# A post-norm attention and FFN layer: FFN weights copied in one transfer and checked after the maxima, seven PSUM banks for the last scores, maxima split on GpSimd

## The chip, the cores and the metric

The kernel runs on one core of a Trainium2 chip. Times are device microseconds from the start to the end of one execution. A profiled execution also has a span, from its first instruction to its last.

## The reference

One transformer layer on x of 4096 tokens by 256 channels, all in float32:

```
qkv = x @ W_attn + b_attn                  # 16 heads of 16 channels
att = softmax(q k^T / 4 + slope_h * (alibi + causal))
x   = layernorm(x + (att v) @ W_proj + b_proj)
h   = silu(x w1^T * s1) * (x w2^T * s2)    # 256 -> 1024
h   = gelu(h h1^T * t1)                    # 1024 -> 1024
h   = gelu(h h2^T * t2)                    # 1024 -> 1024
out = layernorm(x + h w3^T * s5)           # 1024 -> 256
```

## The kernel before

Three stages follow each other, each a block of five instruction streams (one per engine) which all have to end before the next block starts.

**project** writes q and k (each split into a high and a low part, `parts`) and v with columns of ones (`v_ones`) to DRAM.

**attention** takes the heads in four groups `g` of four. A group has eight blocks `tb` of 512 queries; block `k = 8 g + tb` has `4 (tb + 1)` steps, one for each 128 keys, so there are 32 blocks and 576 steps. In a step TensorE computes four scores (line 446) into three PSUM banks `score_psum`, ScalarE takes the exponential of each (line 520), GpSimd zeroes the future in steps on the diagonal (line 600), and TensorE weighs the values two steps later (line 463). The row maxima have to be known before a block's scores, since their negatives are two rows of `Qs`. They are computed ahead as entries of a ring: TensorE writes an entry (line 427, on the diagonal also masks, line 430) into one of four banks `max_psum`, and VectorE reduces it (line 542). After a block's last entry VectorE takes the block's negated maxima (line 548) and splits them in a high and a low part (lines 552 and 554). Five entries later a "turn" entry transposes them on TensorE (line 414), VectorE copies them out (line 536), and GpSimd sends them into `Qs` (line 593). The function `plan` writes the order of all of this out by hand: about four ring entries lie among the four scores of a step. TensorE's turn waits for `neg_ready` and, like every entry, for `ring_free`, the entry four before it being reduced.

Meanwhile SyncE loads the next group's q, k and v between blocks, and brings the FFN weights over: `ffn_w` has 22 chunks of 128 x 1024 floats (512 KB each). In block k, chunk k - 2 is loaded into `w_stage` and chunk k - 3 is stored from there to `ffn_w_copy` in DRAM. VectorE ORs each chunk into `seen_bits` (line 561), in the block after its load, at the block's fourth step, among its reductions:

```python
m = NT * g + tb - CHUNK_AT - 1
if s == SUB - 1 and 0 <= m < CHUNKS:
    see_chunk(m)
```

At its end SyncE loads `w_proj`, biases, scales, the first six chunks (`w_early`, line 397) and the attention output of the first 512 tokens (`load_rows`, line 621); VectorE divides by the sums (lines 629 and 631). The low bits that were seen choose, at run time, between two forms of the FFN's matmuls.

**ffn** then runs over eight blocks of 512 tokens. It begins with line 784 (projection) and loads the other 16 chunks (`w_late`) at its start.

Of the kernel before, what the change touches and what calls it, by code (L numbers as in the profile page):

```python
# [28 lines left out]
TB = 512  # L29
DMA = 16  # L30
# [14 lines left out]
BEYOND_F32R = 0xFFF  # L45

# [165 lines left out]
def plan(NT, SUB, G):  # L212
# [5 lines left out]

    LEAD = 4
# [42 lines left out]
    return steps, first_step, ring, ring_at  # L262


def attention(nc, dram, T, C, H, F, shared):
# [7 lines left out]
    steps, first_step, ring, ring_at = plan(NT, SUB, G)  # L273
    NSTEP, NRING, NTB = len(steps), len(ring), G * NT
    RINGS = 4
    SLOTS = 3
# [4 lines left out]
    with ExitStack() as ctx:  # L281
# [20 lines left out]

        max_psum = ps("max_psum", [P, RINGS, TB], F32)
        score_psum = ps("score_psum", [P, SLOTS, TB], F32)
# [7 lines left out]
        small_done = sem("small_done")  # L312
# [11 lines left out]
        chunk_loaded = sem("chunk_loaded")  # L324
        chunk_stored = sem("chunk_stored")
# [3 lines left out]
        CHUNKS = dram["ffn_w"].shape[0]  # L329
        CHUNK_AT = 2  # L330
        assert CHUNK_AT + CHUNKS + 1 < NTB

# [26 lines left out]
        def _(sp):  # L359
# [7 lines left out]
            for g in range(G):  # L367
                for c in range(NT):
                    k = NT * g + c
                    if c == NT - 1 and g + 1 < G:  # L370
                        for vc in range(NT):
                            sp.wait_ge(pv_done, first_step[k] + SUB * (vc + 1) + PSLOTS // 4)
                            load_v(sp, g + 1, vc)
                    sp.wait_ge(scores_ready, 4 * first_step[k + 1])
                    if g + 1 < G:
                        load_q(sp, g + 1, c)
                    if c == NT - 1 and g + 2 < G:
                        for kc in range(NT):
                            load_k(sp, g + 2, kc)
                    m = k - CHUNK_AT - 1  # L380
                    if 0 <= m < CHUNKS:
                        sp.wait_ge(chunk_loaded, DMA * m + DMA)
                        sp.dma_start(dram["ffn_w_copy"][m], w_stage[:, m % 2]).then_inc(chunk_stored, DMA)
                    m = k - CHUNK_AT
                    if 0 <= m < CHUNKS:
                        if m >= 2:
                            sp.wait_ge(seen_step, m)
                            sp.wait_ge(chunk_stored, DMA * (m - 1))
                        sp.dma_start(w_stage[:, m % 2], dram["ffn_w"][m]).then_inc(chunk_loaded, DMA)

            sp.dma_start(shared.w_proj[:], dram["w_proj"].rearrange("(k p) n -> p k n", p=P)).then_inc(shared.early_loaded, DMA)
            for rows, name in ((shared.b_proj, "b_proj"), (shared.s5, "s5")):
                sp.dma_start(rows[:], dram[name].rearrange("p (a c) -> p a c", a=2)).then_inc(shared.early_loaded, DMA)
            sp.dma_start(shared.scales[:], dram["scales"]).then_inc(shared.early_loaded, DMA)
            sp.wait_ge(chunk_stored, DMA * CHUNKS)
            w_early = shared.w_early
            sp.dma_start(w_early[:], dram["ffn_w_copy"][0:w_early.shape[1]].rearrange("n p f -> p n f")
                         ).then_inc(shared.early_loaded, DMA)
# [3 lines left out]

        @block.tensor
        def _(pe):
# [3 lines left out]
            def ring_entry(r):  # L408
# [3 lines left out]
                if kind == "turn":  # L412
                    pe.wait_ge(neg_ready, what + 1)
                    nc.tensor.transpose(max_psum[0:32, r % RINGS, 0:P],
                                        neg_parts[:, what % NT].rearrange("p h a x -> p (h a x)").bitcast(F32), ident[:]
                                        ).then_inc(ring_ready, 1)
                    return
# [718 lines left out]
```

## Time and profile before

| | |
|---|---|
| median of 3 runs | 2496.49 us (2490.86 to 2498.46) |
| profiled execution: time, span | 2495.03 us, 2492.9 us |
| busy: TensorE, VectorE, ScalarE, GpSimd | 2315.0, 1734.8, 1451.7, 150.0 us |
| line 542, VectorE maxima | 2176 reductions, 1308.3 us busy |
| line 520, ScalarE exponentials | 2304, 1121.6 us busy |
| line 561, VectorE sees a chunk | 22, 26.8 us busy, 59.9 us idle before them |
| mean granted TensorE clock | 0.941 |

Busy times overlap between engines, so they do not add up to the span; what counts in a stretch is the engine that the others wait for there. The clock is a share of full speed: 1.00 is 2.4 GHz and 0.50 is 1.2 GHz.

### The profile page before, as it was taken

Reading aid. Unit: us, or ns where it says so; the run is one execution under the profiler, and the core shown is the slowest. Engines: PE = TensorE matmul, PEld = TensorE weight load, DVE = VectorE, ACT = ScalarE, POOL = GpSimd, SP = SyncE. Lnnn points to the kernel's source line nnn. Section 1 sums busy time; section 2 is a strip of 40 time slices with the busy share of each in tenths; the row PEclk is TensorE's granted clock in tenths of the full one; section 3 lists DMA queues with packets and bytes.
Section 4 is the critical chain, followed back from the end, with each engine's and each line's share of the span. In section 5 each row is a group of like instructions: output and inputs, shape, how many; then the busy total and the mean of one; then the engine's idle time right before and its main releaser. Section 6 shows DMA issues by size and latency. Waiting matters only on the chain. (4 is left out here: it accounts for less than half of the span.)

```text
span 2492.9 us, 37081 instructions
## 1 busy us (share of the span) xinstructions
PE 2315.0 (93%) x13794; PEld 1282.0 (51%) x13794; DVE 1734.8 (70%) x2967; ACT 1451.7 (58%) x2820; POOL 150.0 (6%) x229
## 2 busy tenths in 40 slices
PE   8699999995999997799999999998599999999998
PEld 4444434442444443344344444432488888888886
DVE  3399999794999996799999899920445435534542
ACT  3336666573777775578777777867234433433342
POOL 0010000000000010000000100000000000000000
PEclk9769999796999999899999999979799999999999
DMA  8851100004100012210011100001501000001000
GB/s 272 286 156 41 29 29 29 29 27 116 57 29 29 29 44 72 84 57 29 29 34 27 50 10 5 6 5 53 201 26 33 9 25 34 8 25 34 8 9 9
DMA packets 81776, 130.07 MB, mean 52 GB/s; under 512 B 12480, under 2 KB 37824, under 8 KB 81616
## 3 DMA queue, kind: packets, MB, share of 16 engines
q1 hardware_dynamic: 73824, 115.01, 14.9%
q10 hardware_dynamic: 4608, 8.39, 0.9%
q0 software_dynamic: 3200, 4.75, 0.7%
q8 instruction: 90, 1.47, 0.2%
q14 instruction: 54, 0.44, 0.1%
HBM read 78.27 MB, written 50.40 MB: 52 GB/s over the span
## 5 line engine op out<-in xcount | busy, mean ns | idle before, releaser
L520 ACT ACTIVATE probs<-score_psum 128x512 f32<-128x512 f32 (+3 forms) x2304 | 1121.6, 567 | 501.6 <-PE score_psum L446 495.5
L542 DVE TENSOR_REDUCE chunk_max<-max_psum 128x1 f32<-128x512 f32 (+3 forms) x2176 | 1308.3, 667 | 109.7 <-PE max_psum L430 55.5
L427 PE MATMUL max_psum<-Ks,Qs 52*128 52x512 f32 (+3 forms) x2304 | 800.8, 440 | 87.3 <-DVE chunk_max L542 61.9
L446 PE MATMUL score_psum<-Qs,Ks 54*128 54x512 f32 (+3 forms) x2304 | 853.4, 456 | 4.9 <-ACT probs L520 4.2
L446 PEld LDWEIGHTS score_psum<-Qs,Ks 54*128 54x128 f32 x2304 | 390.9, 192 | 607.0 <-ACT probs L520 554.3
L463 PE MATMUL y_psum<-probs,Vs 128*32 128x512 f32 (+3 forms) x4608 | 600.2, 594 | 4.7 <-POOL probs L600 4.7
L427 PEld LDWEIGHTS max_psum<-Ks,Qs 52*128 52x128 f32 x2304 | 396.6, 195 | 167.1 <-DVE chunk_max L542 131.1
L826 PE MATMUL hid_psum<-hid_hi,w_late 128*128 128x512 f32 x1024 | 406.5, 397 | 0.0
L826 PE MATMUL hid_psum<-hid_lo,w_late 128*128 128x512 f32 x1024 | 404.5, 395 | 0.0
L974 DVE TENSOR_TENSOR hid_lo<-full_f,hid_hi 128x512 fp32r<-128x512 f32 x192 | 134.8, 702 | 270.9 <-ACT hid_hi L894 269.9
L892 ACT ACTIVATE full_f<-hid_psum,scales 128x512 f32<-128x512 f32 x128 | 88.2, 689 | 311.6 <-PE hid_psum L826 287.1
L826 PEld LDWEIGHTS hid_psum<-hid_hi,w_late 128*128 128x128 f32 x1024 | 192.3, 188 | 46.3
L826 PEld LDWEIGHTS hid_psum<-hid_lo,w_late 128*128 128x128 f32 x1024 | 192.3, 188 | 46.3
L463 PEld LDWEIGHTS y_psum<-probs,Vs 128*32 128x32 f32 x4608 | 92.4, 110 | 161.4 <-issue 108.6
L629 DVE RECIPROCAL sums<-sums 128x512 f32<-128x512 f32 x16 | 53.5, 3346 | 119.6 <-DMA sums<-yT_dram 119.6
L430 PE MATMUL max_psum<-mask_cols,mask_rows 64*128 64x128 bf16 (+1 forms) x1024 | 121.8, 218 | 0.0
L600 POOL TENSOR_SCALAR_AFFINE_SELECT probs<-probs 128x512 f32<-128x512 f32 x128 | 80.8, 634 | 624.7 <-ACT probs L520 624.6
L981 DVE SCALAR_TENSOR_TENSOR full_f<-hid_psum,scales,gate 128x512 f32<-128x512 f32 x64 | 47.5, 750 | 98.8 <-ACT gate L882 67.3
L811 PE MATMUL hid_psum<-x1T_hi,w_early 128*128 128x512 f32 x256 | 102.9, 402 | 4.0 <-DVE x1T_lo L967 2.1
L811 PE MATMUL hid_psum<-x1T_lo,w_early 128*128 128x512 f32 x256 | 102.3, 400 | 0.0
L593 POOL DMA_DIRECT2D Qs<-neg_rows x64 | 36.1, 569 | 917.2 <-DVE neg_rows L536 857.1
L894 ACT ACTIVATE hid_hi<-hid_psum,scales 128x512 fp32r<-128x512 f32 x128 | 87.2, 681 | 0.0
(63 smaller groups left out, 1022.2 us busy)
## 6 DMA issues: line engine op xcount, KB each, us to landing
parts_dram<-parts SPq DMA_DIRECT2D x32, 512.0 KB, 6.8
Qs<-parts_dram SPq DMA_DIRECT2D x192, 64.0 KB
Ks<-parts_dram SPq DMA_DIRECT2D x192, 64.0 KB, 2.5
w_stage<-ffn_w_dram SPq DMA_DIRECT2D x22, 512.0 KB, 5.4
ffn_w_copy_dram<-w_stage SPq DMA_DIRECT2D x22, 512.0 KB, 3.1
v_ones_dram<-v_ones SPq DMA_DIRECT2D x32, 256.0 KB, 5.5
Vs<-v_ones_dram SPq DMA_DIRECT2D x32, 256.0 KB, 2.8
yT_dram<-acc ACTq DMA_DIRECT2D x32, 256.0 KB, 4.0
```

The costliest lines, as they stand in the source:

```text
L427: mm = nc.tensor.matmul(max_psum[:, r % RINGS, at:at + w], Qs[rows, tb, slot, u * P:(u + 1) * P], Ks[rows, g % 2, c, slot, 0:w], start=Tru ...
L430: mm = nc.tensor.matmul(max_psum[:, r % RINGS, at + w - P + HALF * part:at + w], mask_rows[all_rows, part], mask_cols[all_rows, part, HALF ...
L446: nc.tensor.matmul(score_psum[:, e % SLOTS, 0:TB - skip], Ks[rows, g % 2, s // SUB, slot, (s % SUB) * P:(s % SUB + 1) * P], Qs[rows, tb, s ...
L463: mm = nc.tensor.matmul(y_psum[32 * j:32 * j + 32, skip:TB], Vs[:, s, j, :], probs[:, (4 * n + j) % PSLOTS, 0:TB - skip], start=s == 0, st ...
L520: nc.scalar.activation(probs[:, e % PSLOTS, 0:TB - skip], score_psum[:, e % SLOTS, 0:TB - skip], ACT.Exp).then_inc(exp_done, 1)
L542: nc.vector.reduce_max(chunk_max[:, tb, half, slots[0]:slots[-1] + 1, u, c], max_psum[:, r % RINGS].rearrange("p (s k) -> p s k", s=len(sl ...
L600: nc.gpsimd.affine_select(probs[:, first:first + 4, 0:P], probs[:, first:first + 4, 0:P], pattern=[[0, 4], [1, P]], compare_op=ALU.is_ge, ...
L811: mm = nc.tensor.matmul(hid_psum[:, (2 * m + t) % RING], weights(w[:, k, m * P:(m + 1) * P]), part, start=(k, c) == (0, 0), stop=(k, c) == ...
L826: mm = nc.tensor.matmul(hid_psum[:, m % RING], weights(w[:, k, m * P:(m + 1) * P]), part, start=(k, c) == (0, 0), stop=(k, c) == (KF - 1, 1))
L892: nc.scalar.activation(full[:, m % RING], hid_psum[:, m % RING], ACT.Gelu, scale=scales[:, 2 + lay, m:m + 1])
L894: nc.scalar.activation(hid_hi[:, 1 - lay, m], hid_psum[:, m % RING], ACT.Gelu, scale=scales[:, 2 + lay, m:m + 1]).then_inc(hi_ready, 1)
L974: nc.vector.tensor_sub(hid_lo[:, lay % 2, m], full[:, m % RING], hid_hi[:, lay % 2, m].bitcast(F32)).then_inc(lo_ready, 1)
```

## The change

FFN weights: SyncE copies all 22 chunks from DRAM to DRAM in one transfer at the end of group 0. At the end of group 2 it loads `w_proj`, the biases, the scales, `w_early` and eight more chunks (`w3`); these eight go into the half of `Ks` that group 2 has used. VectorE ORs nothing during the maxima. After the last of them it ORs `w_early` and `w3` where they lie, and the last eight chunks through `w_stage`. `load_rows(0)` is issued as soon as block 30's scores are out. The k of group g + 1 is loaded block by block during group g, together with its q. Scores: `max_psum` and `score_psum` are one tile `psum` of seven banks, and once no ring entry is left, the scores go round all seven. Negated maxima: the cast and the subtraction that split them are GpSimd's, in the place of the program where the block's last entry stands.

```diff
+    alone = 4 * max(n for n, ranges in enumerate(ring_at) if any(len(q) for q in ranges)) + 4
+    bank, before = [], []
+    for e in range(4 * len(steps)):
+        if e < alone + RINGS + SLOTS:
+            before.append(e - SLOTS if e < alone else e - RINGS - SLOTS)
...
+        else:
+            before.append(e - RINGS - SLOTS)
+            bank.append(bank[before[e]])
...
-                pe.wait_ge(exp_done, e + 1)
+                if before[e] is None:
+                    pe.wait_ge(ring_free, NRING + 1 + bank_turn(e))
+                else:
+                    pe.wait_ge(exp_done, before[e] + 1 + SLOTS)
...
+                if 1 <= g < G - 1 and c < NT - 1:
+                    load_k(sp, g + 1, c)
+                    if c == NT - 2:
+                        load_k(sp, g + 1, NT - 1)
+                if k == NT - 1:
+                    sp.dma_start(dram["ffn_w_copy"], dram["ffn_w"]).then_inc(w_copied, DMA)
+                if k == NT * (G - 1) - 1:
+                    sp.wait_ge(w_copied, DMA)
...
+                    for m in range(KF):
+                        sp.dma_start(w3[:, m], dram["ffn_w_copy"][EARLY + m]).then_inc(shared.w3_loaded, DMA)
...
-                    nc.vector.tensor_copy(neg_parts[:, tb, :, 0], whole).then_inc(small_done, 1)
-                    dve.wait_ge(small_done, small + 2)
-                    nc.vector.tensor_sub(neg_parts[:, tb, :, 1], whole, neg_parts[:, tb, :, 0].bitcast(F32)
-                                         ).then_inc(neg_ready, 1)
...
-                m = NT * g + tb - CHUNK_AT - 1
-                if s == SUB - 1 and 0 <= m < CHUNKS:
-                    see_chunk(m)
-
+
+            dve.wait_ge(shared.early_loaded, EARLY_DMAS * DMA)
+            for m in range(EARLY):
+                see(m, shared.w_early[:, m])
+            dve.wait_ge(shared.w3_loaded, KF * DMA)
+            for m in range(KF):
+                see(EARLY + m, w3[:, m])
+            for m in range(KF):
+                dve.wait_ge(chunk_loaded[m % 2], DMA * (m // 2 + 1))
+                see(EARLY + KF + m, w_stage[:, m % 2])
...
+            def split_max(g, tb):
+
+                k = NT * g + tb
+                pool.wait_ge(neg_done, k + 1)
+                whole = neg_max[:, tb].rearrange("p h s u -> p h (s u)")
+                nc.gpsimd.tensor_copy(neg_parts[:, tb, :, 0], whole).then_inc(neg_split, 1)
+                pool.wait_ge(neg_split, k + 1)
+                nc.gpsimd.tensor_sub(neg_parts[:, tb, :, 1], whole, neg_parts[:, tb, :, 0].bitcast(F32)
+                                     ).then_inc(neg_ready, 1)
```

SyncE, end of group 0. `Vs` is the next group's v, `Ks` with `parts_dram` its k; the pair of `Qs` rows stands twice for a block, once per half of the rows. Before:

```order
L353 DMA Vs<-v_ones_dram 128x512 x8
L338 DMA Qs<-alibi_q_rows_dram 4x2x512
L342 DMA Qs<-parts_dram 16x2x512 x3
L349 DMA Ks<-parts_dram 16x2x512 x48
L383 DMA ffn_w_copy_dram<-w_stage 128x1024
L389 DMA w_stage<-ffn_w_dram 128x1024
```

The same place after the change, to the end of the next block:

```order
L370 DMA Vs<-v_ones_dram 128x512 x8
L355 DMA Qs<-alibi_q_rows_dram 4x2x512
L359 DMA Qs<-parts_dram 16x2x512 x3
L398 DMA ffn_w_copy_dram<-ffn_w_dram 176x16384
L366 DMA Ks<-parts_dram 16x2x512 x6
```

The 48 loads of k that stood ahead of the chunk's transfers are gone from this place; the copy, as 176 rows of 64 KB, stands there, and six loads of k come a block later.

SyncE, end of attention and start of the FFN. `yT` and `sums` are `load_rows`. Before:

```order
L391 DMA w_proj<-w_proj_dram 128x2x256
L393 DMA b_proj<-b_proj_dram 128x512
L393 DMA s<-s_dram 128x512
L394 DMA scales<-scales_dram 128x32
L397 DMA w_early<-ffn_w_copy_dram 128x6x1024
L621 DMA yT<-yT_dram 64x1x512
L621 DMA sums<-yT_dram 64x1x512
L728 DMA x<-x_dram 128x4x256
L737 DMA w_late<-ffn_w_copy_dram 128x1024 x16
```

After, from the end of group 2 on (the biases and scales between the first two rows are left out):

```order
L401 DMA w_proj<-w_proj_dram 128x2x256
L406 DMA w_early<-ffn_w_copy_dram 128x6x1024
L409 DMA Ks<-ffn_w_copy_dram 128x1024 x8
L653 DMA yT<-yT_dram 64x1x512
L653 DMA sums<-yT_dram 64x1x512
L416 DMA w_stage<-ffn_w_copy_dram 128x1024 x8
L758 DMA x<-x_dram 128x4x256
L766 DMA Ks<-ffn_w_copy_dram 128x1024 x8
```

The loads that stood behind the last scores stand eight blocks earlier, and of the 16 loads at the FFN's start eight are left.

VectorE, around the maxima of a block in group 0. Before:

```order
L561 TENSOR_TENSOR seen_bits<-seen_bits,w_stage 128x1024
L542 TENSOR_REDUCE chunk_max<-max_psum 128x1 x4
L548 TENSOR_REDUCE neg_max<-chunk_max 128x16
L552 CAST neg_parts<-neg_max 128x2x8
L554 TENSOR_TENSOR neg_parts<-neg_max,neg_parts 128x2x8
L536 CAST neg_rows<-max_psum 32x128
```

GpSimd at such a place after the change:

```order
L611 DMA Qs<-neg_rows 2x8x128 x2
L627 CAST neg_parts<-neg_max 128x2x8
L629 TENSOR_TENSOR neg_parts<-neg_max,neg_parts 128x2x8
L611 DMA Qs<-neg_rows 2x8x128 x2
L618 AFFINE_SELECT probs<-probs 128x4x128 x4
```

The cast and the subtraction went from VectorE's queue to GpSimd's, between the sending of one block's maxima and that of the next, in one queue with the select of the diagonal steps.

## Rows read from the trace of the kernel before

**Rows 1.** Stretches: engines' busy us, granted clock, DMA share, GB/s.

```profile
113.00:1637.00 1524.00, 1434.08 (x9803) 628.65 (x9803) 1354.57 (x2328) 1062.56 (x2183) 110.85 (x183) 0.93 0.15 44
1637.00:1667.00 30.00, 29.37 (x112) 9.14 (x116) 1.35 (x2) 17.40 (x39) 3.45 (x6) 0.50 0.03 10
1667.00:1729.00 62.00, 59.44 (x316) 17.60 (x312) 0.00 (x0) 53.06 (x103) 0.00 (x0) 1.00 0.00 1
1766.00:1787.00 21.00, 11.67 (x36) 9.22 (x37) 7.45 (x23) 3.06 (x4) 2.17 (x3) 0.66 0.93 364
```

**Rows 2.** Waits: whole span, then three stretches at group ends (total, times, longest us).

```profile
DVE seen_bits L561 <- DMA w_stage<-ffn_w_dram: 59.9, 3, 28.9
...
PE max_psum L427 <- DVE chunk_max L542: 26.9, 2, 26.7
...
PE max_psum L427 <- DVE chunk_max L542: 28.1, 2, 27.9
...
PE max_psum L427 <- DVE chunk_max L542: 3.7, 2, 3.5
```

**Rows 3.** VectorE's timeline: negated maxima of groups 2 and 3, one chunk seen.

```profile
1113.20 0.25 DVE L548 TENSOR_REDUCE neg_max<-chunk_max 128x16 f32<-128x96 f32 x1
...
1158.52 1.21 DVE L561 TENSOR_TENSOR seen_bits<-seen_bits,w_stage 128x1024 int32<-128x1024 int32 x1
...
1266.81 0.29 DVE L548 TENSOR_REDUCE neg_max<-chunk_max 128x16 f32<-128x128 f32 x1
...
1482.73 0.25 DVE L548 TENSOR_REDUCE neg_max<-chunk_max 128x16 f32<-128x96 f32 x1
...
1634.67 0.29 DVE L548 TENSOR_REDUCE neg_max<-chunk_max 128x16 f32<-128x128 f32 x1
```

**Rows 4.** Timeline of one turn in group 3 (start, us; idle before in brackets).

```profile
1552.94 0.27 DVE L548 TENSOR_REDUCE neg_max<-chunk_max 128x16 f32<-128x112 f32 x1
...
1553.24 0.17 DVE L552 CAST neg_parts<-neg_max 128x16 fp32r<-128x16 f32 x1
1553.45 0.17 DVE L554 TENSOR_TENSOR neg_parts<-neg_max,neg_parts 128x16 fp32r<-128x16 f32 x1
1553.54 2.48 DVE L542 TENSOR_REDUCE chunk_max<-max_psum 128x1 f32<-128x512 f32 x4
...
1554.28 0.28 PE L414 MATMUL max_psum<-ident_f,neg_parts 128*32 128x128 f32 x1 [0.79 <-DVE chunk_max L542]
```

**Rows 5.** Groups of GpSimd's own operations (busy us, mean ns, idle before).

```profile
L755 POOL TENSOR_TENSOR rstd<-var_eps,minus_half 128x4 f32<-128x4 f32 x16 | 18.9, 1182 | 693.1 <-DVE var_eps L926 693.1
L762 POOL COPY x_kept<-x 128x1024 f32<-128x1024 f32 x8 | 8.3, 1036 | 1.6 <-DVE x L932 1.6
...
L749 POOL MEMSET minus_half<- 128x4 f32 x1 | 0.1, 101 | 31.4 <-POOLq L281 31.4
```

**Rows 6.** Timeline from attention's last matmuls to the FFN's first.

```profile
1735.01 0.43 PE L463 MATMUL y_psum<-probs,Vs 128*32 128x128 f32 x8 [0.52 <-POOL probs L600]
...
1735.50 0.60 ACT L509 ACTIVATE acc<-y_psum 128x512 f32<-128x512 f32 x1 [1.25 <-PE y_psum L463]
1735.77 0.43 SPq L397 DMA_DIRECT2D w_early<-ffn_w_copy_dram  x1
...
1765.37 0.69 DVE L631 TENSOR_TENSOR yT<-yT,sums 128x512 f32<-128x512 f32 x1
...
1766.57 5.38 PE L784 MATMUL row_psum<-w_proj,yT 128*128 128x256 f32 x16 [31.13 <-PEq L281]
```

**Rows 7.** Timeline of ScalarE in the last scores, two steps per row.

```profile
1671.48 4.21 ACT L520 ACTIVATE probs<-score_psum 128x512 f32<-128x512 f32 x8 [0.54 <-PE score_psum L446]
...
1676.24 4.21 ACT L520 ACTIVATE probs<-score_psum 128x512 f32<-128x512 f32 x8 [0.55 <-PE score_psum L446]
```

**Rows 8.** Stores of the attention output: landing of all 32, two issues in group 3.

```profile
DMA to landing us min/median/max: 2.0/4.0/7.3
...
1371.87 0.37 ACTq L511 DMA_DIRECT2D yT_dram<-acc  x1
...
1403.09 0.64 ACT L509 ACTIVATE acc<-y_psum 128x512 f32<-128x512 f32 x1
```

More of the change, by code:

```diff
@@ L29 @@
 TB = 512
+RINGS = 4
+SLOTS = 3
 DMA = 16
@@ L261, in plan @@
     assert r == len(ring)
-    return steps, first_step, ring, ring_at
+    alone = 4 * max(n for n, ranges in enumerate(ring_at) if any(len(q) for q in ranges)) + 4
[3 more added lines that the diff above has]
+            before.append(e - SLOTS if e < alone else e - RINGS - SLOTS)
+            bank.append(RINGS + e % SLOTS if e < alone else (len(ring) - alone + e) % RINGS if e < alone + RINGS
+                        else RINGS + (e - RINGS) % SLOTS)
+        else:
+            before.append(e - RINGS - SLOTS)
+            bank.append(bank[before[e]])
+    for e in range(alone, alone + RINGS):
+        before[e] = None
+    return steps, first_step, ring, ring_at, bank, before
 def attention(nc, dram, T, C, H, F, shared):
@@ L272, in attention @@
     ROWS = QK_ROWS + 2
-    steps, first_step, ring, ring_at = plan(NT, SUB, G)
+    steps, first_step, ring, ring_at, bank, before = plan(NT, SUB, G)
     NSTEP, NRING, NTB = len(steps), len(ring), G * NT
-    RINGS = 4
-    SLOTS = 3
     PSLOTS = 12
@@ L311, in attention @@
         ring_free = sem("ring_free")
-        small_done = sem("small_done")
+        neg_done = sem("neg_done")
+        neg_split = sem("neg_split")
         neg_ready = sem("neg_ready")
@@ L365, in _ @@
                 load_k(sp, 1, c)
[L367 to L396, printed above, removed]
@@ L400, in _ @@
             sp.wait_ge(y_stored[0], DMA * (NT * (G - 1) // 2 + 1) + 1)
             load_rows(sp, dram, shared, 0)
+            for m in range(KF):
+                if m >= 2:
+                    sp.wait_ge(seen_step, EARLY + KF + m)
+                sp.dma_start(w_stage[:, m % 2], dram["ffn_w_copy"][EARLY + KF + m]
+                             ).then_inc(chunk_loaded[m % 2], DMA)
         @block.tensor
@@ L437, in maxima, with bank_turn @@
                     ring_entry(r)
+            def bank_turn(e):
+                return e - before.index(None)
             def score(n, j):
@@ L602, in hide_future @@
                                         channel_multiplier=-1).then_inc(masked, 1)
+            def split_max(g, tb):
[6 more added lines that the diff above has]
+                                     ).then_inc(neg_ready, 1)
             for n in range(NSTEP):
+                g, tb, s = steps[n]
                 for entries in ring_at[n]:
                     for r in entries:
-                        if ring[r][0] == "turn":
-                            send_max(ring[r][1])
-                if steps[n][2] >= SUB * steps[n][1]:
+                        kind, what = ring[r]
+                        if kind == "turn":
+                            send_max(what)
+                        elif what[-1]:
+                            split_max(what[0], what[1])
+                if s >= SUB * tb:
                     hide_future(n)
@@ L734, in _ @@
             load(0, True)
-            for lay, loaded in enumerate((w3_loaded, w4_loaded)):
-                for k in range(KF):
-                    sp.dma_start(w_late[:, KF * lay + k], dram["ffn_w_copy"][3 * KC + KF * lay + k]
-                                 ).then_inc(loaded, DMA)
+            for k in range(KF):
+                sp.dma_start(w4[:, k], dram["ffn_w_copy"][3 * KC + KF + k]).then_inc(w4_loaded, DMA)
             load(1, False)
@@ L1052, in build @@
         shared.alibi_copied = sem("alibi_copied")
-        with nc.sbuf_tensor("Ks", [P, 2, NT, 2, TB], F32R) as Ks, nc.sbuf_tensor("mask_rows", [P, 2, P], BF16) as mask_rows, \
+        shared.w3_loaded = sem("w3_loaded")
+        shared.Ks = sb("Ks", [P, 2, NT, 2, TB], F32R)
+        shared.w3, shared.w4 = (shared.Ks[:, p].bitcast(F32).rearrange("p n s t -> p (n s t)").rearrange("p (k f) -> p k f", f=F)
+                                for p in range(2))
+        with nc.sbuf_tensor("mask_rows", [P, 2, P], BF16) as mask_rows, \
                 nc.sbuf_tensor("mask_cols", [P, 2, P], BF16) as mask_cols, \
                 nc.sbuf_tensor("seen_bits", [P, F], I32) as seen_bits:
-            shared.Ks = Ks
             shared.mask_rows = mask_rows
```

65 lines of the change are left out of this document (37 added, 28 removed).

## The prediction

> **What bounds the kernel now.** I began with the busy time by stretches. From 113 to 1637 us, the maxima, VectorE is busy 1354.6 of 1524 us; from there to 1735 it does nothing for the scores, the clock is at 0.50 for 30 us and then at 1.00 for 62, and ScalarE has 53.1 of those 62 us [rows 1]. So attention has two regimes: VectorE leads while maxima are computed, ScalarE or TensorE afterwards. The FFN keeps TensorE full and is hardly touched. Next I read the list of waits for what VectorE itself waits for. Its largest entry in attention is 59.9 us in 3 waits for `w_stage`, and in the same three stretches TensorE stands still for 26.7, 27.9 and 3.5 us, released by VectorE [rows 2]: VectorE, held by a DMA, holds the ring, the ring holds TensorE, TensorE holds ScalarE. These stretches are the group ends; the order of SyncE shows why: 48 loads of k stand ahead of the chunk that VectorE wants ten microseconds later. Last I read the timeline where the blocks meet: TensorE idles 31.1 us between its last weighing and the first projection, while SyncE, which issued the 3 MB of `w_early` only at 1735.77, loads and VectorE divides [rows 6].
>
> **The change part by part.** The sum is made against the profiled execution's 2495.0 us; the median of the runs is 1.5 us above it.
>
> *The three waits.* No chunk is awaited during the maxima any more. What they cost is what TensorE lost, not what VectorE lost, since the ring's four banks are still used up as VectorE stops: the three longest, 26.7 + 27.9 + 3.5 = 58.1 us [rows 2]. Could something else be late at these places? q and k of group g + 1 are now loaded block by block during group g, and the plan has maxima at most 36 steps ahead of the scores. From the end of block (g, c) to block (g + 1, c) are 144 - 4 (c + 1) steps, at least 112; less the 36, 76 steps remain, at some 2.4 us. I take nothing for late loads.
>
> *The 22 ORs.* Each is 1.21 us [rows 3]. The trace has a comparison of its own for what one is worth: groups 2 and 3 run the same plan, but between their negated maxima of blocks 6 and 8 (the 96- and the 128-wide reduction) group 2 has two ORs and group 3 none. The distances are 1266.81 - 1113.20 = 153.61 and 1634.67 - 1482.73 = 151.94 us [rows 3]: 1.67 us for two, 0.84 each, 70% of the operation. 22 x 0.84 = 18.5 us. Bounds: all of it, 26.7, and half, 13. The same ORs now come after the maxima, where VectorE has nothing else. That cover is some 98 us, from 1637 to 1735. Behind it stand 22 x 1.2 = 27 us of ORs, of which the last eight wait for loads, and two divisions of about 4 us each; the loads of `w_stage` start once block 30's scores are out, about 20 us into the cover. I put the end of this chain 20 to 30 us before the last scores. If the cover went, each late microsecond would count in full.
>
> *The split of the maxima.* VectorE loses two operations of 0.17 us; from the cast's start to the next reduction it is 1553.54 - 1553.24 = 0.30 us [rows 4]. At the same 70%, 32 x 0.30 x 0.7 = 6.7 us of gain, if the turn does not come later. Now the turn starts 1.07 us after the negated maxima are there (1552.94 + 0.27 to 1554.28), waiting for one more reduction to clear its bank [rows 4]. After the change that reduction ends 0.30 sooner, so GpSimd has some 0.8 us for hand-over, cast and subtraction of 16 elements without any loss. No row shows these. GpSimd's copy of 1024 elements takes 1.04 us, a memset 0.10, and its power on 4 elements 1.18 [rows 5]. From the copy and the memset 0.1 to 0.2 us each, about 0.7 with the hand-overs: no loss. From the power row 2 x 1.18 plus hand-overs, 2.7 us, 1.6 later than now: 32 x 1.6 = 51 us lost. I take the first, since these two are a copy and a plain two-input operation and not a power. The Trainium skill (GPSIMD Engine Reference, section Engine selection) speaks against the move: elementwise work belongs on VectorE, GpSimd being about twice as slow with two inputs. By that, as an estimate from this page, cast and subtraction take 0.2 to 0.4 us each, which still about fits the 0.8; this term would then be some 4 us instead of 6.7.
>
> The split also stands ahead of the select of diagonal steps in GpSimd's queue. There the select, and the weighing that waits for it, can be up to about 1 us late; by the order this concerns some seven blocks whose last entry falls in a diagonal step, and I take 2 us lost (0 to 7).
>
> *The FFN boundary.* Everything that the first projection needs is there beforehand. What stays on the path is the copy of the last sums, its store, and the end of the block: the copy ends at 1736.10, a store lands after 4.0 us (2.0 to 7.3) [rows 8], and now the projection starts 0.5 us after the block's last operation (1766.06 to 1766.57) [rows 6]. 1736.1 + 4.0 + 0.5 = 1740.6 instead of 1766.6: 26 us gained (22 to 28).
>
> *Seven banks.* In the stretch at full clock ScalarE computes 8 exponentials in 4.21 us and then waits 0.54 for a score: a period of 1676.24 - 1671.48 = 4.76 [rows 7]. With four more banks TensorE can be seven scores ahead, so I take ScalarE as full: 62 / 4.76 x 0.54 = 7.0 us. In the 30 us at 0.50 TensorE is busy 29.4 [rows 1], and banks give it nothing unless the clock comes back sooner; at most half of these steps' excess, some 7 us. I take 0 (0 to 7).
>
> *The copy.* 22 x 512 KB = 11.5 MB on one queue, at the 364 GB/s of a full stretch [rows 1] 32 us, and if reading and writing share that rate, 63. Later loads on that queue have the 76 steps found above, over 180 us. But the store of block 7's output starts at about the same time; ScalarE needs its buffer two blocks later, as between 1371.87 and 1403.09, 31 us less the 4 us stall in it, 27 [rows 8]. If the store shares the engines fairly it lands in time; if it waits for the whole copy ScalarE stands for 5 to 36 us. I take 4.
>
> Sum: 58.1 + 18.5 + 6.7 - 2 + 26 + 7 - 4 = 110, and 2495 - 110 = **2385 us**.
>
> **The rivals.**
> - *The clock stays up* (faster). TensorE idles 0.79 us at a turn [rows 4], and its mean clock in the maxima is 0.93 [rows 1]. Without the long stalls, with quicker turns and more banks, part of the missing 0.07 comes back. Only part of it was ever on the path, VectorE leading. A quarter of 1524 x 0.07 is 27 us: about 2358.
> - *The copy holds a store.* The longest landing, 7.3 us, shows that stores do suffer under other traffic, against 4.0 [rows 8]; that even 7.3 is far from 27 speaks against. Price 24 us more: about 2409. The Trainium skill (DMA: Bandwidth & Descriptors, section Queues, rings and completion order) says that a DMA engine takes turns between queues by whole packets; with rows of 64 KB in the copy, a store of many small packets would by that be held for most of the copy. No row before shows such traffic.
> - *TensorE leads, not VectorE.* Then the ORs and the split give nothing, as TensorE's wait for masks and scores takes their place: 25 us less, 2410. The 0.84 us of the comparison speaks against.
> - *GpSimd is slow at the split*, as its power: 2385 + 51 + 7, about 2440.
> - *The low bits come too late.* If the chain of ORs, loads and divisions ends after the last store, the boundary keeps part of its 31 us: about 2400. The change would then not do at the boundary what it says.
> - *Slower.* The split waits in GpSimd's queue behind a select that waits for exponentials, TensorE waits for the split, and the exponentials wait for TensorE: a delay of a step or two at each turn. It decides from 110 / 32 = 3.4 us per turn on, over a step of 2.4 us; at 4 us the time is 2495 - 110 + 128 = 2513. Against it: only the last entries in diagonal steps have a select ahead of them.
>
> **How the numbers follow.** Forecast, within 15 us of 2385: 0.50. Clock 0.14, copy 0.11, TensorE 0.10, low bits late 0.04, GpSimd slow 0.08, slower 0.03. The time is the forecast's, 2385. From 2350 to 2413 the range holds the clock, copy and TensorE cases and leaves out the slow GpSimd, the slower case and some of the clock's far end, about 2 in 10. A change under 0.3%, 7 us, cannot be told from none here; no case ends there but by chance. Faster 0.96, same 0.01, slower 0.03.
>
> **What would show each step.** No VectorE wait for `w_stage` during the maxima and no TensorE wait over 5 us at the group ends. Distances between negated maxima in groups 1 and 2 like those of group 3, all some 0.2 us shorter. GpSimd's cast and subtraction at 0.1 to 0.3 us each, and the turn at most 1.1 us after the negated maxima. TensorE's idle before the first projection about 5 us; ScalarE without idle in the last scores at full clock. Wrong I would be by a GpSimd operation of 1 us, a wait of ScalarE for a store early in group 1, or a low clock through stretches that now have a full one.

## The result, and the profile after

The changed kernel took 2356.8 us (median of 4 runs, 2349.7 to 2359.2) against 2497.5 us before: a ratio of 0.9437, 95% interval [0.941, 0.9464], 141 us less. That lies in the range, but not within 15 us of 2385: the direction and the largest terms came as worked out, and the sum was some 30 us too small. Five later runs of the same kernel took 2350.1 us (ratio 0.9412 [0.9398, 0.9427]); this repeat is the measure for the experiments. It stands at the very edge of the range, whose low end, 2350, was set for the rival of the clock and not for the sum.

Both programs can be cut at the same four instants: the first and last negated maxima, the last copy of sums and the first projection. In us of the profiled executions:

| stretch | before | after | repeat | gain forecast | gain, repeat |
|---|---|---|---|---|---|
| up to the first negated maxima | 123.5 | 126.4 | 127.0 | 0 | -3.5 |
| to the last negated maxima | 1511.2 | 1420.2 | 1410.8 | 77.3 | 100.4 |
| to the end of the last copy of sums | 101.4 | 79.0 | 79.0 | 7 | 22.4 |
| to the first projection | 30.5 | 4.6 | 4.6 | 26 | 25.9 |
| the FFN | 726.3 | 727.4 | 727.6 | 0 | -1.3 |

The first row varies from 123.5 to 127.6 us over the profiles of all kernels here, so its 3.5 us cannot be told from none. The gains in the second and third rows are too large for the forecast, and both have the clock in them. The changed kernel's busy time by stretches, in the columns of [rows 1] (TensorE, its weight loads, VectorE, ScalarE and GpSimd, each with its number of operations, then granted clock, DMA share, GB/s):

```profile
126.35:1546.51 1420.16, 1405.19 (x9750) 615.81 (x9750) 1315.60 (x2227) 1061.24 (x2181) 123.79 (x244) 0.96 0.15 44
1546.51:1576.51 30.00, 25.79 (x168) 8.13 (x168) 19.27 (x17) 24.36 (x55) 7.22 (x8) 0.89 0.27 80
1576.51:1625.52 49.01, 47.23 (x310) 15.41 (x306) 19.39 (x15) 47.31 (x102) 2.54 (x4) 1.00 0.20 65
1630.13:1651.13 21.00, 12.23 (x36) 9.53 (x37) 7.35 (x21) 2.97 (x4) 2.07 (x2) 0.58 0.75 279
```

The clock rose from 0.93 to 0.96 during the maxima, and from 0.50 to 0.89 in the 30 us after them; after that ScalarE has 47.3 of 49 us. Its timeline there has one unbroken row where [rows 7] has a pause of 0.54 us after every eight:

```profile
1569.71 53.07 ACT L541 ACTIVATE probs<-psum 128x512 f32<-128x512 f32 x112 [1.44 <-PE psum L467]
```

The only wait for `w_stage` left stands behind the maxima (VectorE's waits; columns as in [rows 2]):

```profile
DVE seen_bits L574 <- DMA w_stage<-ffn_w_copy_dram: 18.0, 7, 9.0
```

A turn in group 3, the block of [rows 4], in the timeline:

```profile
1466.61 0.27 DVE L568 TENSOR_REDUCE neg_max<-chunk_max 128x16 f32<-128x112 f32 x1
1466.94 0.20 POOL L627 CAST neg_parts<-neg_max 128x16 fp32r<-128x16 f32 x1 [35.15 <-DVE neg_max L568]
1467.22 0.22 POOL L629 TENSOR_TENSOR neg_parts<-neg_max,neg_parts 128x16 fp32r<-128x16 f32 x1
...
1467.59 0.27 PE L429 MATMUL psum<-ident_f,neg_parts 128*32 128x128 f32 x1 [0.44 <-DVE chunk_max L563]
```

GpSimd needs 0.20 and 0.22 us, and the turn comes 0.98 us after the start of the negated maxima, where it came after 1.34 [rows 4]; it still waits for a reduction, not for GpSimd. Last, the boundary, to be read against [rows 6]:

```profile
1624.92 0.60 ACT L530 ACTIVATE acc<-y_psum 128x512 f32<-128x512 f32 x1 [1.25 <-PE y_psum L484]
...
1630.13 1.19 PE L812 MATMUL row_psum<-w_proj,yT 128*128 128x256 f32 x2 [5.27 <-PEq L297]
```

TensorE idles 5.27 us before the projection, no longer 31.13.

### The profile page after: what moved, and what is told of

It is laid out like the page before. It is cut to its first block and busy times, and to the rows that moved or that the text cites. A ratio compares the mean times of both kernels' runs of the same rounds, so it can differ in the third digit from the quotient of the medians.

```text
span 2357.5 us, 37012 instructions
## 1 busy us (share of the span) xinstructions
PE 2273.1 (96%) x13794; PEld 1269.8 (54%) x13794; DVE 1731.9 (73%) x2903; ACT 1447.1 (61%) x2820; POOL 166.8 (7%) x293
## 2 busy tenths in 40 slices
DMA packets 76784, 122.72 MB, mean 52 GB/s; under 512 B 11920, under 2 KB 37264, under 8 KB 76448
## 3 DMA queue, kind: packets, MB, share of 16 engines
q1 hardware_dynamic: 68832, 107.66, 14.9%
q0 software_dynamic: 3200, 4.75, 0.8%
## 5 line engine op out<-in xcount | busy, mean ns | idle before, releaser
L563 DVE TENSOR_REDUCE chunk_max<-psum 128x1 f32<-128x512 f32 (+3 forms) x2176 | 1311.6, 667 | 111.6 <-PE psum L445 56.3
L541 ACT ACTIVATE probs<-psum 128x512 f32<-128x512 f32 (+3 forms) x2304 | 1117.1, 600 | 392.0 <-PE psum L467 387.2
L467 PE MATMUL psum<-Qs,Ks 54*128 54x512 f32 (+3 forms) x2304 | 833.4, 450 | 1.3 <-ACT probs L541 0.3
L442 PE MATMUL psum<-Ks,Qs 52*128 52x512 f32 (+3 forms) x2304 | 784.1, 434 | 25.9 <-DMA Ks<-parts_dram 21.9
L467 PEld LDWEIGHTS psum<-Qs,Ks 54*128 54x128 f32 x2304 | 383.3, 190 | 591.6 <-ACT probs L541 553.1
L442 PEld LDWEIGHTS psum<-Ks,Qs 52*128 52x128 f32 x2304 | 392.7, 193 | 87.1 <-DVE chunk_max L563 49.4
L854 PE MATMUL hid_psum<-hid_hi,Ks 128*128 128x512 f32 x1024 | 406.5, 397 | 0.0
L854 PE MATMUL hid_psum<-hid_lo,Ks 128*128 128x512 f32 x1024 | 404.5, 395 | 0.0
L854 PEld LDWEIGHTS hid_psum<-hid_lo,Ks 128*128 128x128 f32 x1024 | 192.3, 188 | 46.3
L854 PEld LDWEIGHTS hid_psum<-hid_hi,Ks 128*128 128x128 f32 x1024 | 192.3, 188 | 46.3
```

Source lines behind the costliest of these rows:

```text
L442: mm = nc.tensor.matmul(psum[:, r % RINGS, at:at + w], Qs[rows, tb, slot, u * P:(u + 1) * P], Ks[rows, g % 2, c, slot, 0:w], start=True, s ...
L467: nc.tensor.matmul(psum[:, bank[e], 0:TB - skip], Ks[rows, g % 2, s // SUB, slot, (s % SUB) * P:(s % SUB + 1) * P], Qs[rows, tb, slot, ski ...
L541: nc.scalar.activation(probs[:, e % PSLOTS, 0:TB - skip], psum[:, bank[e], 0:TB - skip], ACT.Exp).then_inc(exp_done, 1)
L563: nc.vector.reduce_max(chunk_max[:, tb, half, slots[0]:slots[-1] + 1, u, c], psum[:, r % RINGS].rearrange("p (s k) -> p s k", s=len(slots) ...
L854: mm = nc.tensor.matmul(hid_psum[:, m % RING], weights(w[:, k, m * P:(m + 1) * P]), part, start=(k, c) == (0, 0), stop=(k, c) == (KF - 1, 1))
```

## The experiments

The first part of the names says what is tried; "changed" and "before" say which kernel was edited. Ratios are to the kernel before on the same chip. The maxima stretch runs from the first to the last negated maxima of the profiled execution; a distance between negated maxima is the time from those of one block to those of the next.

| run | edited | median us | ratio, 95% interval | maxima stretch, us |
|---|---|---|---|---|
| again | changed | 2350.1 | 0.9412 [0.9398, 0.9427] | 1410.8 |
| k_spread | before | 2477.9 | 0.9926 [0.9907, 0.9944] | 1489.6 |
| no_chunk_wait | before | 2436.2 | 0.9746 [0.9721, 0.9772] | 1450.1 |
| seven_before | before | 2475.5 | 0.9908 [0.9891, 0.9924] | 1518.0 |
| three_banks | changed | 2376.2 | 0.9516 [0.9498, 0.9535] | 1411.1 |
| split_vector | changed | 2364.3 | 0.9474 [0.9456, 0.9493] | 1425.2 |
| ors_back | changed | 2370.5 | 0.9493 [0.9474, 0.9511] | 1432.0 |
| ors_split | changed | 2381.2 | 0.9527 [0.9504, 0.9549] | 1452.0 |
| copy_rows | changed | 2349.5 | 0.9414 [0.9392, 0.9435] | 1412.8 |
| no_masks | changed | 2331.3 | 0.9338 [0.9316, 0.9359] | 1395.1 |
| turn_later | changed | 2366.9 | 0.9487 [0.9463, 0.951] | 1426.8 |
| turn_mixed | changed | 2344.1 | 0.9387 [0.9369, 0.9404] | 1405.3 |

**The repeat, again** (no edit).

> The changed kernel itself, as the measure for the others on this chip. The same ratio to the kernel before as already seen, 0.944, within 0.003; in its profile the long block of group 2's start (58.3 us between negated maxima in the first profile, 52.0 us in its copy with other rows) shows whether the low clock there is a property of the kernel (58 again) or falls here and there (52).

The ratio held. Beside the start of group 2's scores (from group 2's fourth to its fifth negated maxima, by windows; the columns of [rows 1]), in the first profile:

```profile
919.02:977.33 58.31, 57.27 (x378) 25.80 (x377) 46.51 (x78) 40.97 (x91) 8.44 (x15) 0.82 0.19 55
```

and in the repeat:

```profile
917.15:969.18 52.03, 50.94 (x380) 23.34 (x377) 46.12 (x78) 40.34 (x91) 8.44 (x15) 1.00 0.21 62
```

The same instructions take 6.3 us more at a mean clock of 0.82, and TensorE is busy nearly throughout in both: such a low stretch falls here in one execution and not in the next. It makes 6.3 of the 8.5 us between the two profiled executions.

**The stall: k_spread.**

```diff
-                    if c == NT - 1 and g + 2 < G:
-                        for kc in range(NT):
-                            load_k(sp, g + 2, kc)
+                    if 1 <= g < G - 1 and c < NT - 1:
+                        load_k(sp, g + 1, c)
+                        if c == NT - 2:
+                            load_k(sp, g + 1, NT - 1)
```

> The kernel before, with one thing of the change: the k of group g + 1 is loaded block by block during group g, no longer as 48 loads at the group's end. The forecast's term: the 58.1 us that TensorE stood still at three group ends come back and nothing else does, so 58 us faster than before, about 2437 us. If the stalls also pulled the clock down behind them (0.50 for 10 us at 605 and 1008 us), 5 to 8 us more, about 2430. If another load is late in their place, less than 40 us come back.

Only 19 us came back. Its list of waits:

```profile
DVE seen_bits L562 <- DMA w_stage<-ffn_w_dram: 29.9, 14, 6.7
```

The 59.9 us in three waits became 29.9 in fourteen. At the three group ends the waits went from 26.5, 28.9 and 4.5 us to 1.7, 6.7 and 4.9; the second of them in VectorE's timeline, before and in k_spread:

```profile
1007.49 1.22 DVE L561 TENSOR_TENSOR seen_bits<-seen_bits,w_stage 128x1024 int32<-128x1024 int32 x1 [28.93 <-DMA w_stage<-ffn_w_dram]
```

```profile
970.78 1.22 DVE L562 TENSOR_TENSOR seen_bits<-seen_bits,w_stage 128x1024 int32<-128x1024 int32 x1 [6.69 <-DMA w_stage<-ffn_w_dram]
```

So the 48 loads of k were nearly all of the first two waits. Ahead of the third there are none (the kernel before loads k at the end of groups 0 and 1 only, `g + 2 < G`), and it stayed. The rest are eleven new waits, 16.7 us in all, at chunks that were in time before: the spread loads of k now stand ahead of these. The longest of them, in SyncE's and VectorE's timelines of k_spread:

```profile
869.63 6.80 SPq L349 DMA_DIRECT2D Ks<-parts_dram  x12
876.47 0.42 SPq L384 DMA_DIRECT2D ffn_w_copy_dram<-w_stage  x1
876.99 0.38 SPq L390 DMA_DIRECT2D w_stage<-ffn_w_dram  x1
```

```profile
882.00 1.22 DVE L562 TENSOR_TENSOR seen_bits<-seen_bits,w_stage 128x1024 int32<-128x1024 int32 x1 [4.18 <-DMA w_stage<-ffn_w_dram]
```

The two blocks with the longest new waits, 4.2 and 3.5 us, became 4.7 and 5.2 us longer between negated maxima, at a granted clock of 0.90. It is the expectation's last case, with the chunks themselves as the loads that are late in other places.

**no_chunk_wait.** The ORs stay in place and wait for nothing.

```diff
-                dve.wait_ge(chunk_loaded, DMA * m + DMA)
-                nc.vector.tensor_tensor(seen_bits[:], seen_bits[:], w_stage[:, m % 2].bitcast(I32), ALU.bitwise_or
+                nc.vector.tensor_tensor(seen_bits[:], seen_bits[:], seen_bits[:], ALU.bitwise_or
```

> The kernel before, where the 22 ORs stand in their places and take their time but take seen_bits itself and wait for no chunk (left out: the weights' low bits are not seen). The 48 loads of k and the chunks' transfers stay as they were. The forecast's term: the three stalls go and nothing takes their place, 58 us faster than before, about 2438 us; with the clock that falls behind the stalls up to 66 us. If spreading k alone gave only 19 us because a chunk that is loaded one block before its use is late by itself, this run shows the full 58 or more; if the stalls' cost was never more than 20 us (something else being late at the same places, as the 48 loads of k in front of q and v), it is again about 20 us faster.

It is 58.4 us faster by the medians, 63 by the ratio, and the maxima stretch is 61.1 us shorter. The block beside the start of group 2's scores took 83.5 us before; here, with all 48 loads of k still in one piece ahead of it:

```profile
942.91:996.75 53.84, 51.99 (x379) 23.72 (x377) 49.59 (x84) 40.35 (x91) 7.57 (x12) 1.00 0.58 162
```

So the term of 58.1 us was right, and nothing was late behind it. The 48 loads cost nothing where no chunk is awaited behind them, and spread over the blocks they only make other chunks late (k_spread): taking the chunks out of the maxima is what removes the stall.

**The banks: three_banks.**

```diff
-        if e < alone + RINGS + SLOTS:
...
+        before.append(e - SLOTS)
+        bank.append(RINGS + e % SLOTS)
```

> The changed kernel with three banks for the last scores too. The forecast's term: ScalarE waits 0.54 us in each 4.76 us again, about 7 us slower than the changed kernel, with a clock like that of the changed kernel. If it is the banks that let the clock rise after the last maxima, the 30 us at 0.50 that the kernel before has there come back: about 20 us slower.

26 us slower than the repeat by the medians; from the last negated maxima to the end of the last copy 99.9 us in place of 79.0. Windows of this stretch:

```profile
1538.12:1558.00 19.88, 17.58 (x99) 5.92 (x99) 18.11 (x16) 13.85 (x32) 6.63 (x8) 0.91 0.04 11
1558.00:1578.00 20.00, 19.48 (x66) 5.30 (x69) 5.28 (x5) 11.74 (x24) 0.00 (x0) 0.52 0.53 165
1578.00:1638.00 60.00, 56.24 (x314) 16.70 (x306) 15.34 (x12) 49.52 (x101) 2.55 (x4) 0.99 0.10 35
```

and ScalarE's timeline at half and at full clock:

```profile
1565.13 2.56 ACT L534 ACTIVATE probs<-psum 128x512 f32<-128x512 f32 x5 [1.44 <-PE psum L460]
...
1572.70 2.56 ACT L534 ACTIVATE probs<-psum 128x512 f32<-128x512 f32 x5 [1.44 <-PE psum L460]
...
1587.68 4.21 ACT L534 ACTIVATE probs<-psum 128x512 f32<-128x512 f32 x8 [0.55 <-PE psum L460]
1592.42 4.21 ACT L534 ACTIVATE probs<-psum 128x512 f32<-128x512 f32 x8 [0.54 <-PE psum L460]
```

The pauses at full clock are back, and so are 20 us at half clock (1558.6 to 1579.1), where eight exponentials take 7.57 us (1565.13 to 1572.70) in place of 4.75. In both kernels 153 exponentials are left at the last negated maxima. Counted by the exponentials that have ended, three_banks is 3.6 us behind the repeat when its clock falls, 9.5 when it has risen, and 20.9 at the end. So some 6 us come in the low stretch and 11 behind it, at full clock. There the forecast's term, the pauses alone, would be 60 / 4.75 x 0.55 = 6.9 us. ScalarE's exponentials in 40 us at full clock (busy us, number, granted clock, DMA share, GB/s), in the repeat:

```profile
1564.00:1604.00 40.00, 40.00 (x85) 1.00 0.26 89
```

and in three_banks:

```profile
1580.00:1620.00 40.00, 35.02 (x69) 1.00 0.11 37
```

By their ends, eight take 3.92 us with seven banks and 4.75 with three: 0.83 us more, not 0.55. An exponential here lasts 0.60 us or more and the next, if its score is there, starts some 0.48 us after it, so a pause costs its idle time and the overlap that it breaks.

**seven_before**, the reverse: before with the change's lines on `alone`, `bank` and `before` in the plan, and

```diff
-        max_psum = ps("max_psum", [P, RINGS, TB], F32)
-        score_psum = ps("score_psum", [P, SLOTS, TB], F32)
+        psum = ps("psum", [P, RINGS + SLOTS, TB], F32)
...
-                pe.wait_ge(exp_done, e + 1)
+                if before[e] is None:
+                    pe.wait_ge(ring_free, NRING + 1 + e - before.index(None))
+                else:
+                    pe.wait_ge(exp_done, before[e] + 1 + SLOTS)
```

> The kernel before with one part of the change: the last scores go round all seven banks. With three banks in the changed kernel the last scores took 99.3 us in place of 78.4, so if the banks alone do it, also ahead of an unchanged boundary and with the ORs in place, about 21 us faster than the kernel before. The forecast's term is 7 us, which comes out if the low clock there (30 us at 0.50) was set by something else of the change and stays.

20.7 us faster by the medians. Its windows and ScalarE's timeline:

```profile
1644.13:1722.42 78.29, 73.43 (x474) 23.67 (x474) 2.98 (x7) 71.69 (x155) 6.20 (x10) 0.96 0.03 9
```

```profile
1666.61 53.07 ACT L534 ACTIVATE probs<-psum 128x512 f32<-128x512 f32 x112 [1.18 <-PE psum L460]
```

The banks alone do it: 78.3 us, a clock of 0.96, with VectorE almost idle beside it. Counted as above, the kernel before is 11.5 us behind seven_before where its clock has risen, 33 us after the last negated maxima, and 23.1 at the end: 11.5 us in the low stretch and 11.6 at full clock. This profile is of the slowest of the six runs, and its maxima stretch is 6.8 us longer than that of the kernel before; the 20.7 us of the medians are a little less than the stretch alone gives.

**split_vector.** Cast and subtraction are VectorE's again.

```diff
...
+                    nc.vector.tensor_copy(neg_parts[:, tb, :, 0], whole).then_inc(neg_split, 1)
+                    dve.wait_ge(neg_split, NT * g + tb + 1)
+                    nc.vector.tensor_sub(neg_parts[:, tb, :, 1], whole, neg_parts[:, tb, :, 0].bitcast(F32)
...
-                        elif what[-1]:
-                            split_max(what[0], what[1])
```

> The changed kernel with cast and subtraction of the negated maxima on VectorE again. The forecast's term: 32 turns by 0.21 us, less 2 us for the select, so about 5 us slower than the changed kernel. By the distances between negated maxima (0.3 to 0.4 us shorter each after the change in the blocks of group 3 at full clock) 10 to 13 us slower. If TensorE leads the maxima, within 2 us of it. If it is the turn that sets the clock, dips at the turns come back and it is 15 us slower or more.

14 us slower than the repeat, and the maxima stretch is 14.4 us longer. In the last three blocks, all at full clock in both, the distances between negated maxima are 0.49, 0.46 and 0.42 us longer: more than the whole of VectorE's 0.30 us. The turn comes 0.36 us later there, which can account for the rest; no run separates the two, nor what the select loses in the changed kernel.

**ors_back.** 22 ORs more, at the old places.

```diff
...
+                m = NT * g + tb - 3
+                if s == SUB - 1 and 0 <= m < CHUNKS:
+                    dve.wait_ge(seen_step, m + 1)
+                    nc.vector.tensor_tensor(seen_bits[:], seen_bits[:], seen_bits[:], ALU.bitwise_or).then_inc(seen_step, 1)
```

> The changed kernel with 22 more ORs (seen_bits with itself, so nothing is waited for) at the places where the kernel before had its own; those after the maxima stay. The forecast's term: 0.84 us each, about 18 us slower than the changed kernel. If TensorE leads the maxima, not more than 3 us slower. If each OR costs all its time, 27 us; if it also lets the clock fall, more than that.

20 us slower than the repeat. The maxima stretch is 21.2 us longer, of which 6.3 lie in one block beside the start of group 3's scores, at a low clock (58.3 us in place of 52.0, one OR in it). The other 14.9 us are 0.71 for each of 21 ORs, some 15.6 for all.

**ors_split**, the edits of split_vector and ors_back together.

> The changed kernel with both put back: 22 more ORs of seen_bits with itself at their old places, and cast and subtraction on VectorE. If the two costs add up, 14 + 8 = 22 us slower than the changed kernel. The kernel before needs 25.8 us between the negated maxima of the first two blocks of group 1, at a clock of 0.61, the changed kernel 18.1 at 1.00, and neither of the two alone brings it back (18.5 and 18.7): if it takes both together to hold the clock down there, 25.8 comes back and the sum is about 30 us; if the chunks' transfers held it, this block stays at 19.

Group 1's first maxima (from its first to its second negated maxima, while the scores are still in group 0), by windows: before, changed, split_vector, ors_back, ors_split.

```profile
476.58:502.39 25.81, 25.81 (x159) 11.78 (x156) 18.28 (x34) 13.91 (x29) 2.40 (x4) 0.61 0.21 69
```

```profile
476.70:494.78 18.08, 17.23 (x151) 8.51 (x147) 16.41 (x30) 13.29 (x28) 3.37 (x7) 1.00 0.15 40
```

```profile
477.65:496.16 18.51, 17.27 (x151) 8.51 (x147) 16.77 (x32) 13.31 (x28) 2.36 (x4) 1.00 0.13 39
```

```profile
477.67:496.32 18.65, 17.79 (x155) 8.92 (x151) 17.46 (x31) 13.43 (x28) 3.37 (x7) 1.00 0.15 39
```

```profile
480.77:506.57 25.80, 25.80 (x159) 11.78 (x157) 18.28 (x34) 13.94 (x29) 2.41 (x4) 0.61 0.10 28
```

With both, the block is back at 25.80 us and a clock of 0.61, as before, though the ORs wait for no chunk; with either alone it stays at 18.5 to 18.7. The other profiles agree: all five kernels here with both parts on VectorE take 25.8 us for it, the nine others 18.0 to 19.5. The maxima stretch is then 1452.0 us, within 2 us of no_chunk_wait, which is the same work. So the second row of the result's table closes: 61.1 us for the waits, from before to no_chunk_wait, and 39.3 from there to the repeat. Of the 41.2 us of ors_split over the repeat, 15.6 + 14.4 are the two prices and some 7 more are this block's; 4 stay open. The times can't confirm that the two together cost more than their sum: this kernel's runs spread from 2369.9 to 2389.4, the profiled one being the slowest, and its median is 31 us over the repeat, where the two alone give 14 + 20.

**no_masks.**

```diff
-                                          Ks[rows, g % 2, c, slot, 0:w], start=True, stop=not diag)
-                    for part in range(2 if diag else 0):
+                                          Ks[rows, g % 2, c, slot, 0:w], start=True, stop=True)
+                    for part in range(0):
```

> The changed kernel without the mask matmuls on the diagonal entries of the maxima (left out: the maxima then include the future). These are 1024 matmuls, 120 us of TensorE's busy time, and take nothing from VectorE. If VectorE leads the maxima as the forecast says, only the 56 us that VectorE waits for them can come back, and of that some 20 to 55 us. If TensorE leads, 70 to 120 us come back.

19 us faster than the repeat, of 120 us of busy time taken from TensorE. VectorE leads, but closely: with the masks gone it is busy 76.2 of the last block's 78.9 us.

**copy_rows.** Both ends of the copy, rows of 2 KB.

```diff
-                    sp.dma_start(dram["ffn_w_copy"], dram["ffn_w"]).then_inc(w_copied, DMA)
+                    sp.dma_start(dram["ffn_w_copy"].rearrange("n p (a f) -> n p a f", a=2), dram["ffn_w"].rearrange("n p (a f) -> n p a f", a=2)).then_inc(w_copied, DMA)
```

> The changed kernel with the copy in rows of 2 KB in place of 64 KB. The time stays that of the changed kernel within 5 us, since no wait for a store stands in its trace. What tells the theories apart is the longest landing of the stores of the attention output, 30.0 us in the changed kernel: if an engine finishes a whole row of the copy before it takes the store's, it falls well below 10 us; if the copy holds the store by the bytes ahead of it in the engines whatever the rows, it stays at 20 us or more.

This run decides nothing on rows: its trace has the same 76,784 packets as the changed kernel's, 76,448 of them under 8 KB, and the copy's are 176 of 64 KB in both, so the cut rows were moved whole again. The longest landing of a store is 30.6 us, against 30.0 without the edit. It stands as one more repeat.

**turn_later and turn_mixed.** A better version was looked for at the turn, where TensorE still waits 0.44 us.

```diff
-            late.append((len(ring) + 4, NT * g + tb))
+            late.append((len(ring) + 8, NT * g + tb))
```

> The changed kernel with the turn nine ring entries after a block's last entry in place of five, so that the negated maxima are split long before TensorE comes to the turn. If TensorE's waits at the turn (0.4 us each at full clock) are paid, 32 times 0.4, some 13 us faster than the changed kernel; if the dips of the clock at the turns of group 0 (0.50 to 0.65 for 5 to 10 us at five places) come from them, 10 us more. If VectorE's reductions are the bound there, no more than 3 us either way.

17 us slower than the repeat. The distances behind blocks 5 and 6 of each group (counted from 0) fell by 0.6 to 0.7 us and those behind blocks 1 and 7 by 0.2 to 0.3, those behind blocks 0, 2 and 4 grew by 0.2 to 0.7 at full clock, and there were new low-clock stretches at or just behind the starts of groups 1 to 3.

```diff
+            late.append((len(ring) + (8 if g and tb in (1, 5, 6, 7) else 4), NT * g + tb))
```

> The changed kernel with the turn nine entries after the last one for blocks 1, 5, 6 and 7 of groups 1 to 3 only, behind which the distances between negated maxima were 0.2 to 0.7 us shorter when all turns were moved, and five for all other blocks. If those gains hold by themselves, some 1.8 us in each of three groups, 5 us faster than the changed kernel; if it was only a shift of the losses, no difference; if the clock falls at other places, slower.

2344.1 us, 6.0 less than the repeat of the changed kernel on the same chip (2339.0 to 2347.3 against 2348.7 to 2350.7). That is 0.26%, under the 0.3% from which the prediction tells a change from none. But the two kernels' runs do not overlap, and the gains stand where they were expected: the seventh block of group 3 takes 69.19 us between negated maxima in place of 69.79, the eighth 79.16 in place of 79.85. It is the fastest version seen here.

## Why the prediction was right, and where it missed

*The three waits: right in size, 58.1 us against 58 to 63 (no_chunk_wait).* That no load would be late in their place held too. The account of why the chunks were late, 48 loads of k ahead of them, holds for two of the three waits, 26.5 and 28.9 us. The third, 4.5 us, has no such loads ahead, and VectorE waits 4.9 there with k spread (k_spread).

*The 22 ORs: 18.5 forecast, some 15.6 measured.* The comparison of groups 2 and 3 held 0.3 us that are not the ORs': in the repeat, with no OR in either, the same two distances are 149.97 and 149.65 us. Less these 0.3, the comparison gives 0.68 each. The cover was there: the last OR ended at 1595.04, the divisions at 1605.2, 20 us before the last copy of sums; 20 to 30 was forecast.

*The split: 6.7 - 2 forecast, 14.4 measured; mis-sized.* I took 70% of VectorE's 0.30 us and gave the turn nothing for coming sooner. In the blocks at full clock the split costs 0.42 to 0.49 us, all of the 0.30 and more; that the rest is the turn, which moved from 1.34 to 0.98 us, fits but was not shown by itself. The 2 us for the select were not measured alone either. GpSimd's 0.20 and 0.22 us are near the low bound from the copy and the memset [rows 5], not near the power. The estimate from the Trainium skill (GPSIMD Engine Reference, Engine selection), 0.2 to 0.4 us each, agrees with these two durations. Its factor of about two does not show at 16 elements, 0.20 and 0.22 us against VectorE's 0.17 [rows 4], and its rule against the move does not hold here, where VectorE has no time to spare and GpSimd has.

*Seven banks: 7 forecast, 21 to 23 measured; this step failed.* It failed in two terms, which measured about the same. At full clock, 7.0 forecast against 11.6 (seven_before) and some 11 (three_banks): I counted ScalarE's idle time of 0.54 us per eight exponentials, where 0.83 are lost. In the low clock, 0 forecast, at most 7, against 11.5 for the kernel before: the sentence "banks give it nothing unless the clock comes back sooner" had the right condition, and I then took 0 for it and 7 as its bound. The clock came back sooner with the banks alone (seven_before), and stayed low for 20 to 30 us without them; why more banks end it is not shown.

*The rival "the clock stays up" came to 2358 us and had a chance of 0.14.* The time agrees; its working does not: it spread a quarter of the missing clock over all maxima, while the runs put it mainly in two places, the 30 us after the maxima (11.5 us) and group 1's first maxima (some 7 us). That its time came out is in part luck. It belonged in the likeliest case, as terms of these two stretches.

*The boundary: 26 forecast, 25.9 measured*, idle 5.27 us where about 5 was said.

*The copy: 4 us lost forecast, at most 0.7 measured* (52.7 us for the block with the copy in it, 52.0 for the same block of groups 2 and 3). The mechanism of the rival was there all the same. The changed kernel's issues around it, and the landing of all 32 stores:

```profile
571.06 0.61 SPq L398 DMA_DIRECT2D ffn_w_copy_dram<-ffn_w_dram  x1
```

```profile
579.38 0.34 ACTq L532 DMA_DIRECT2D yT_dram<-acc  x1
...
626.74 0.65 ACT L530 ACTIVATE acc<-y_psum 128x512 f32<-128x512 f32 x1
```

```profile
DMA to landing us min/median/max: 2.0/2.6/30.0
```

The copy lands after 38.1 us, at 609.2, and the store issued at 579.38 after 30.0, at 609.4: it was held to the copy's end, and the next store, issued at 597.48, took 13.4 us. The packets in the trace show how. From 582 to 606 us 112 packets of these two stores start, of 2 KB each, and 120 of the copy, of 64 KB each, which take 3.1 us on average: about one for one. When the copy's last 64 KB packets have started, the other 144 of the stores follow within 5 us. That is what the rule on packets would give (the Trainium skill, DMA: Bandwidth & Descriptors, Queues, rings and completion order); the trace agrees. It cost nothing because the copy was issued 1.7 us after block 7's store, not ahead of it; the store that was held longest is the next one, whose buffer ScalarE wants at 626.74, 17 us after it landed.

*TensorE leads*: VectorE leads, as no_masks and the prices of the ORs and the split show, though TensorE is busy 1405 of 1420 us.

## What to carry to other kernels

A term that is zero "unless the clock comes back" wants its own bounds, worked out at both clocks: 8 exponentials took 7.57 us at 0.5 with three banks, and 4.75 with three or 3.92 with seven at 1.0, and the low stretch cost as much as all the pauses behind it. Price a pause by the spacing of the operations with and without it, not by the idle time alone. When a wait is put down to what stands ahead in a queue, ask what these loads will stand ahead of at their new place. And a small operation between two engines can cost more than its own time on the busy engine: here 0.30 us of VectorE's work cost 0.42 to 0.49 us a block.

## What the hardware showed that was not expected

A stretch at half clock can stand although TensorE is busy all the time: in the kernel before, at group 1's first maxima, it reaches from 462.7 to 496.8 us, TensorE busy in all 34.1 us at a granted 0.50, and in all 5.00 from 455 to 460 ahead of it. In the changed kernel the clock falls at 464.3 and is back after 10.2 us. Which of the two it is hung on 1.5 us of VectorE's work per block, an OR and the split, of which neither alone kept the clock low. Another such stretch of some 20 us (the start of group 2's scores, 6.3 us lost) came in one execution of the changed kernel and not in its repeat; what starts and ends them is left open here.
